# An edge sort whose comparisons read one side from SBUF and one from PSUM, in half-size instructions

### Which function is being tuned?

```python
hp = relu(layernorm(x) @ Wp.T + bp) ** 2
agg = segment_sum(edge_weight[:, None] * hp[src], dst, N) ** 0.5
x = x + h @ W1.T + b1 + agg @ W2.T + b2                  # h is the relu before it was squared
...
e = leaky_relu(a_src[src2] + a_dst[dst2])                # src2, dst2: the unsorted edges, with loops
alpha = softmax of e over the edges of each destination
agg = segment_sum(h[src2] * alpha, dst2, M)
out = x + sum over the top 2 of 4 experts of gate * (gelu(x @ W1[e] + b1[e]) @ W2[e] + b2[e])
```

### What does the change do?

The two sides of each comparison are kept in separate halves: the keys with the compared bit 0 in 512 columns of SBUF, those with it 1 in one bank of PSUM. A stage writes its minima and maxima straight into the two halves that the next stage compares, so each instruction covers half of what it did: four of 256 elements for two of 512, or eight of 128 for four of 256 in the stages of the first nine blocks (k below 10) that don't close a block. Before a turn, and at the end, the stage writes the whole row into SBUF. After a turn only one half is copied out of PSUM. The plan's prices and budgets change too.

```diff
+SORT_BUDGETS = (5.2, 7.0)
...
+        turn_ps = flat[:, 2 * 512:2 * 512 + FC]
+        low_sb = [keys[1][:, i * (FC // 2):(i + 1) * (FC // 2)] for i in range(2)]
+        high_ps = [ps[:, 7, :], ps[:, 2, :]]
...
-            cur = [0]
+            whole = (keys[0], None)
+            state = {"low": whole, "high": whole, "n": 0, "turns": 0}
...
+            def view(place, chosen):
+
+                ap, absent = place
...
+                ap = ap.rearrange(f"p ({' '.join(names)}) -> p {' '.join([f'f{b}' for b in picked] + rest)}", **sizes)
+                for b in picked:
+                    ap = ap[:, chosen[b]]
+                return ap
+
             def swap_stage(k, j):
...
                     if i >= 1:
-                        step(V.tensor_scalar(keys[a], keys[a], sgn[:, i - 1:i], None, ALU.mult))
+                        step(*[V.tensor_scalar(a, a, sgn[:, i - 1:i], None, ALU.mult) for a in parts])
                     if k < ELOG:
-                        step(V.tensor_scalar(keys[a], keys[a], sgn[:, i:i + 1], None, ALU.mult))
...
-                        m = FC // (2 * d)
-                        v = src.rearrange("p (m s i) -> p s m i", m=m, s=2)
-                        w = keys[b].rearrange("p (m s i) -> p s m i", m=m, s=2)
-                        step(V.tensor_tensor(w[:, 0], v[:, 0], v[:, 1], ALU.min),
-                             V.tensor_tensor(w[:, 1], v[:, 0], v[:, 1], ALU.max))
...
+                        step(*[V.tensor_scalar(a, a, sgn[:, i:i + 1], None, ALU.mult) for a in parts])
+                if turns_before(k, j):
+                    turned(bit)
+                low, high, n = state["low"], state["high"], state["n"]
+                ahead = STAGES.index((k, j)) + 1
+                last = ahead == len(STAGES)
+                gather = last or turns_before(*STAGES[ahead])
+                then = None if gather else STAGES[ahead][1] % FLOG
+                to = [whole, whole] if gather else [(low_sb[n % 2], then), (high_ps[n % 2], then)]
+                ops = []
+                for z in range(2 if k < FLOG else 1):
+                    for half in range(2):
+                        for side in range(1 if gather else 2):
+                            at = {bit: 0}
+                            if k < FLOG:
+                                at[k] = z
+                            if not gather:
+                                if at.get(then, side) != side:
+                                    continue
+                                at[then] = side
+                            ops.append(V.tensor_tensor(view(to[side], {**at, bit: half}), view(low, at),
+                                                       view(high, {**at, bit: 1}), (ALU.min, ALU.max)[half ^ z]))
+                step(*ops)
+                state.update(low=to[0], high=to[1], n=n + 1)
...
-            def turned(a):
+            def turned(bit):
...
-                step(V.tensor_copy(keys[a], flat[:, 2 * 512:2 * 512 + FC]))
-                return keys[a]
+                rest = view((turn_ps, None), {bit: 0})
+                low = (low_sb[1], bit)
+                step(V.tensor_copy(view(low, {bit: 0}), rest))
+                state.update(low=low, high=(turn_ps, None), n=0)
...
-    steps, room = [[]], BUDGET
+    steps, room, last = [[]], SORT_BUDGETS[1], None
     for kind, a, b in work:
-        took = {"keys": 8.0, "length": 4.0, "turn": 4.0, "stage": 1.4, "hist": 3.4, "cum": 5.0, "marks": 8.0}[kind]
-        if took > room and steps[-1]:
+        took = {"keys": 8.0, "length": 4.0, "turn": 3.4, "stage": 2.3 if a < FLOG else 1.7, "hist": 3.4, "cum": 5.0, "marks": 8.0}[kind]
+        if (took > room or kind != last and "hist" in (kind, last)) and steps[-1]:
             steps.append([])
-            room = BUDGET
+            room = BUDGET if kind == "hist" else SORT_BUDGETS[len(steps) % 2]
         steps[-1].append((kind, a, b))
         room -= took
+        last = kind
```

More of the change, by code:

```diff
@@ L375, in _ @@
             sp.wait_ge(key_end, 1)
-            sp.dma_start(key_tab.rearrange("(p t) -> p t", p=P), keys[len(STAGES) % 2]).then_inc(key_st, 16)
+            sp.dma_start(key_tab.rearrange("(p t) -> p t", p=P), keys[0]).then_inc(key_st, 16)
             sp.wait_ge(key_st, 16)
@@ L383, in _ @@
             sp.wait_ge(key_cp, 16 * P)
-            sp.dma_start(keys[1 - len(STAGES) % 2], key_rows).then_inc(fetched, 16)
+            sp.dma_start(keys[1], key_rows).then_inc(fetched, 16)
             def store_x2(n):
@@ L871, in _ @@
                     if kind == "turn":
-                        turn_keys(turns, keys[b])
+                        turn_keys(turns, keys[0])
                         turns += 1
@@ L1168, in row_length @@
                 dve.wait_ge(len_rdy, 1)
+            def view(place, chosen):
+                ap, absent = place
+                names, sizes, picked, above = [], {}, [], FLOG
+                for b in sorted(chosen, reverse=True):
+                    if above - b > 1:
+                        names.append(f"r{b}")
+                        sizes[f"r{b}"] = 1 << (above - b - 1)
+                    if b != absent:
+                        names.append(f"f{b}")
+                        sizes[f"f{b}"] = 2
+                        picked.append(b)
+                    above = b
+                if above:
+                    names.append("r")
+                    sizes["r"] = 1 << above
+                rest = [n for n in names if n[0] == "r"]
+                ap = ap.rearrange(f"p ({' '.join(names)}) -> p {' '.join([f'f{b}' for b in picked] + rest)}", **sizes)
+                for b in picked:
+                    ap = ap[:, chosen[b]]
+                return ap
@@ L1170, in swap_stage @@
             def swap_stage(k, j):
-                a, b = cur[0], 1 - cur[0]
-                d = 1 << j
+                bit = j % FLOG if j >= FLOG else j
                 if j == k - 1 and k > FLOG - 1 and k - FLOG < 8:
                     i = k - FLOG
+                    parts = [state["low"][0]] if state["low"] is state["high"] else [state["low"][0], state["high"][0]]
                     if i >= 1:
-                        step(V.tensor_scalar(keys[a], keys[a], sgn[:, i - 1:i], None, ALU.mult))
+                        step(*[V.tensor_scalar(a, a, sgn[:, i - 1:i], None, ALU.mult) for a in parts])
@@ L1205, in swap_stage @@
-                cur[0] = b
-                if (k, j) == STAGES[-1]:
+                        step(*[V.tensor_scalar(a, a, sgn[:, i:i + 1], None, ALU.mult) for a in parts])
[6 more added lines that the diff above has]
+                then = None if gather else STAGES[ahead][1] % FLOG
@@ L1207, in swap_stage @@
+                step(*ops)
+                state.update(low=to[0], high=to[1], n=n + 1)
+                if last:
                     V.memset(scrap[:, 3:4], 0.0).then_inc(key_end, 1)
-            n_turn = [0]
-            def turned(a):
+            def turned(bit):
                 V.tensor_copy(spread[0:1, 3:4], zeros[0:1, 1:2]).then_inc(key_rdy, 1)
-                n_turn[0] += 1
-                dve.wait_ge(key_tp, n_turn[0])
-                step(V.tensor_copy(keys[a], flat[:, 2 * 512:2 * 512 + FC]))
-                return keys[a]
+                state["turns"] += 1
+                dve.wait_ge(key_tp, state["turns"])
+                rest = view((turn_ps, None), {bit: 0})
+                low = (low_sb[1], bit)
+                step(V.tensor_copy(view(low, {bit: 0}), rest))
+                state.update(low=low, high=(turn_ps, None), n=0)
@@ L1285, in marks @@
                 dve.wait_ge(fetched, 16)
-                k_i = keys[1 - cur[0]].bitcast(I32)
-                t_i = keys[cur[0]].bitcast(I32)
+                k_i = keys[1].bitcast(I32)
+                t_i = keys[0].bitcast(I32)
                 row_end = dve.value_load(row_i[0:1, 1:2], min_val=2 * CH - 1, max_val=FC - 1)
@@ L1619, in unit_needs, with turns_before @@
     return [n for n, (lo, hi) in enumerate(PARTS) if lo <= last < hi][0]
+def turns_before(k, j):
+    return (j >= FLOG and j == k - 1) or (j == FLOG - 1 and k > FLOG)
 def plan_steps():
     work = [("keys", 0, 0), ("length", 0, 0)]
-    cur = 0
     for k, j in STAGES:
-        if (j >= FLOG and j == k - 1) or (j == FLOG - 1 and k > FLOG):
-            work.append(("turn", 0, cur))
+        if turns_before(k, j):
+            work.append(("turn", 0, 0))
         work.append(("stage", k, j))
-        cur = 1 - cur
     work += [("hist", c, 0) for c in range(FC // HIST_CH)]
     work += [("cum", 0, 0), ("marks", 0, 0)]
-    steps, room = [[]], BUDGET
+    steps, room, last = [[]], SORT_BUDGETS[1], None
     for kind, a, b in work:
-        took = {"keys": 8.0, "length": 4.0, "turn": 4.0, "stage": 1.4, "hist": 3.4, "cum": 5.0, "marks": 8.0}[kind]
-        if took > room and steps[-1]:
+        took = {"keys": 8.0, "length": 4.0, "turn": 3.4, "stage": 2.3 if a < FLOG else 1.7, "hist": 3.4, "cum": 5.0, "marks": 8.0}[kind]
```

(4 more changed lines are left out.)

### What did one profiled run look like?

The page is one execution under the profiler, slowest core; times in us unless marked ns, Lnnn a source line. Parts: engine busy times, 40 slices in busy tenths (PEclk is TensorE's granted clock), DMA queues, the critical chain, the costliest instruction groups (busy, mean ns, idle before and its releaser), DMA issues.

```text
span 2461.7 us, 23452 instructions
## 1 busy us (share of the span) xinstructions
PE 1526.9 (62%) x6750; PEld 1092.4 (44%) x6750; DVE 1174.5 (48%) x3188; ACT 357.9 (15%) x573; POOL 1703.4 (69%) x1750
## 2 busy tenths in 40 slices
PE   3655565556544454333669999999958787875000
PEld 2444454445544444333555565656534444543000
DVE  8587666777989884222571212121211212121498
ACT  2200000000000000000232323232313222221000
POOL 1477777777777777777477777777777777777520
PEclk8765666666666665555789999999978888988555
DMA  8121111112222211111362222222212211222756
GB/s 216 59 91 46 49 50 49 51 49 58 56 54 55 62 53 50 52 52 51 72 165 47 51 48 52 46 52 46 53 16 52 46 34 35 52 53 47 231 215 215
DMA packets 144579, 174.45 MB, mean 71 GB/s; under 512 B 61232, under 2 KB 113468, under 8 KB 144375
## 3 DMA queue, kind: packets, MB, share of 16 engines
q0 software_dynamic: 55424, 65.19, 12.4%
q1 hardware_dynamic: 76139, 76.27, 10.0%
q10 hardware_dynamic: 12940, 32.09, 3.8%
HBM read 114.64 MB, written 59.31 MB: 71 GB/s over the span
## 4 chain that ended last, share of the span: by engine, by line
POOL 67%; issue 22%; DVE 6%; PE 2%; SPq 1%; DMA 1%; DVEq 0%; ACT 0%; POOLq 0%; ACTq 0%
POOL ring L477 33%; POOL big_h L518 31%; DVE big_x L1596 2%; POOL adst_edge L508 2%; PE ps L767 1%; SPq L329 1%; PE ps L911 1%; POOL big_h L538 0%; DVE st L1040 0%; PE ps L757 0%; DMA big_h<-carry_tab 0%; DVE big_t L1076 0%; DVEq L1596 0%; DMA carry_tab<-big_h,carry_idx 0%; DVE ring L1067 0%
## 5 line engine op out<-in xcount | busy, mean ns | idle before, releaser
L477 POOL DMA_INDIRECT ring<-hp_tab,g_cols x832 | 824.3, 991 | 270.5 <-issue 265.6
L518 POOL DMA_INDIRECT big_h<-src_tab,s_src x800 | 766.1, 958 | 243.8 <-issue 243.8
L841 PE MATMUL ps<-ring 128*128 128x128 f32 x1664 | 381.6, 422 | 534.3 <-issue 335.4
L841 PEld LDWEIGHTS ps<-ring 128*128 128x128 f32 x1664 | 355.6, 325 | 553.6 <-issue 533.3
L946 PE MATMUL ps<-big_t,big_x 128*128 (+1 forms) x896 | 386.6, 589 | 132.2 <-ACT big_x L666 123.1
L958 PE MATMUL ps<-big_x 128*112 128x256 f32 x1792 | 441.4, 389 | 10.8 <-ACT big_x L666 10.8
L1428 DVE TENSOR_TENSOR big_h<-big_h 128x128 f32<-128x128 f32 x25 | 7.9, 317 | 791.0 <-DMA big_h<-src_tab,s_src 791.0
L958 PEld LDWEIGHTS ps<-big_x 128*112 128x112 f32 x1792 | 304.7, 177 | 105.5 <-issue 21.4
L946 PEld LDWEIGHTS ps<-big_t,big_x 128*128 128x128 f32 x896 | 180.8, 207 | 306.1 <-issue 230.0
L1130 DVE TENSOR_SCALAR ring<-iota_row,g_cols 128x128 f32<-128x128 f32 x832 | 227.2, 366 | 2.7 <-issue 2.5
L1138 DVE TENSOR_TENSOR big_h<-big_h,ps 128x128 f32 x104 | 30.1, 289 | 267.7 <-PE ps L841 234.0
(11 more groups left out here) (297 smaller groups left out, 1327.4 us busy)
## 6 DMA issues: line engine op xcount, KB each, us to landing
y_tab<-ring ACTq DMA_DIRECT2D x14, 1792.0 KB, 7.7
big_t<-y_tab SPq DMA_DIRECT2D x9, 2048.0 KB, 10.1
ring<-hp_tab,g_cols POOLq DMA_INDIRECT x832
big_h<-src_tab,s_src POOLq DMA_INDIRECT x800
rec_tab<-big_h SPq DMA_DIRECT2D x25, 384.0 KB
big_x<-x SPq DMA_DIRECT2D x7, 896.0 KB, 11.9
big_x<-x_tab SPq DMA_DIRECT2D x1, 6272.0 KB, 21.9
ring<-y_tab SPq DMA_DIRECT2D x3, 2048.0 KB, 10.6
```

The lines of the kernel that those rows point to most:

```text
L477: pool.indirect_dma_start(out=g_ring[:, g % 2, j, :], out_offset=None, in_=hp_tab, in_offset=bass.IndirectOffsetOnAxis(ap=srcT[:, g, j:j + ...
L518: pool.indirect_dma_start(out=rec_in[:, s, j, :], out_offset=None, in_=src_tab, in_offset=bass.IndirectOffsetOnAxis(ap=s_src[:, c * CH + j ...
L841: mm = nc.tensor.matmul(ps[:, s, 0:P], g_ring[:, s, j, :], oh_ring[:, s, j, :], start=(j == 0), stop=(j == ET - 1))
```

### How long did it take before?

| what | value |
| --- | --- |
| median of 3 runs | 2463.31 us (2461.65 to 2466.86) |
| profiled execution: its own time, its span | 2463.46 us, 2461.7 us |
| busy: GpSimd, TensorE, VectorE, ScalarE | 1703.4, 1526.9, 1174.5, 357.9 us |
| chain that ended last | GpSimd 67%, issue 22%, VectorE 6%, TensorE 2% |
| of it, gathers of the first graph (L477), of the second (L518) | 33%, 31% |
| first and last start of a first-graph gather | 94.0 us, 1183.0 us |
| granted TensorE clock, mean | 0.751 |

### What did the forecast say?

GpSimd was taken to set the pace until the last of the first graph's 832 gathers. Of 34 us regained there 31 us were kept, with VectorE's added time costing nothing: 2432 us, between 2418 and 2456.

### What happened to the run time?

The edit saved 1.4% of the run time.

| | before | after |
| --- | --- | --- |
| median | 2465.09 us of 4 runs (2461.65 to 2467.4) | 2430.55 us of 4 runs (2429.35 to 2432.0) |
| ratio, 95% interval | | 0.9862 (0.985 to 0.9874) |
| span of the profiled execution | 2461.7 us | 2430.2 us |
| gathers of the first graph: busy time | 824.3 us | 794.5 us |
| gathers of the first graph: last start | 1183.0 us | 1153.4 us |

The kernel is 1.4% faster. The 832 gathers lost 29.8 us of busy time and the last one starts 29.6 us earlier; the program behind it is 1.9 us shorter (2461.7 - 1183.0 = 1278.7 us before, 2430.2 - 1153.4 = 1276.8 us after). The two profiled executions took 2463.46 and 2432.0 us, 31.5 us apart, so the traces show 3 us less than the medians' 34.5 us. VectorE did more, not less.

A forecast was written before the change was run, and what follows sets the result against it.

The forecast's parts named there:

- two SBUF operands hold the gathers up: In the sort, VectorE instructions reading two SBUF operands slow GpSimd's gathers: 369 in 500 us against 396 in the next 500.
- The size, 31 us: Gathers during the sort: 27 lost at 1.26 us are worth 34 us; 31 us kept, as some work stays SBUF-only.
- nothing behind the gathers takes the gain back: After the first graph's last gather: the same work follows on the same path, so the gathers' earlier end is kept.
- The price: VectorE time added in the sort: 0.32 us on 108 stages, 0.61 us on 45 early ones, at most 62 us.
- The wider plan: Sort over about 60 groups, not some 48: added VectorE time is free while a group stays below about 10.1 us.

### Why was the prediction right?

The main cause of the 34.5 us: VectorE's sort almost nowhere still reads two SBUF operands at once, so it hardly holds up the indirect gathers any more by which GpSimd paces the first 1.18 ms. Their busy time fell from 824.3 to 794.5 us and their last start from 1183.0 to 1153.4 us. With the halves that the change keeps in PSUM put into SBUF, all else as changed, the kernel took 2483.0 us and the gathers 846.1 us.

Point by point:

- That two SBUF operands hold the gathers up was inferred from two stretches with equal VectorE load and unequal numbers of gathers, 369 and 396. It held, and in both directions: with the histogram's second operand moved from PSUM into SBUF, the gathers there became the slow ones, one lasting 7.59 us, and the kernel took 2638.6 us. VectorE's own instruction kept its 2.28 us; only GpSimd waited. The Trainium skill (SBUF — State Buffer, "Who interferes with whom") says that a VectorE instruction with two SBUF inputs contends with a GpSimd instruction that reads SBUF; that gather of 7.59 us agrees. Two operands are not the whole rule, though: in the change a sign flip, one SBUF tensor times a column of signs, still had a gather of 1.48 us beside it.
- The size, 31 us, came from the 27 gathers that the stretch with most of the sort (100 to 600 us) lacked against the next 500 us, less 3 us for work that stays in SBUF. That stretch got back 24 (369 to 393). At 0.944 us each, its gathers had lost 34.2 us before (382.5 - 369 x 0.944) and lose 4.1 us after (375.1 - 393 x 0.944). The last gather starts 29.6 us earlier, and the program ends 31.5 us earlier in the trace; the medians' other 3 us come of which executions were profiled.
- That nothing behind the gathers takes the gain back held: 1278.7 us from the last gather's start to the end before, 1276.8 after.
- The price was given as at most 62 us of VectorE time, from mean durations of single instructions. That bound was far above what happened: VectorE's busy time rose by 13.6 us (1174.5 to 1188.1), and GpSimd's idle time before the gathers stayed at 270.5 and 270.6 us. The bound counted all 153 stages, but by the trace's instruction counts 15 full-row stages keep two instructions of 512 and 9 early ones keep four of 256, which leaves about 52 us. It also added up durations that overlap. Full-row stages take 1.45 us where they took 1.32, since instructions of 256 start 0.33 us apart although each lasts 0.42, and each turn copies 0.69 us where it copied 1.23.
- The wider plan was taken to be what keeps that price off the path. This step was not borne out, as the plan wasn't needed for it: with the half-size stages packed by the old prices the kernel took 2433.5 us, a ratio of 0.9861 to before against 0.9862 with the new ones. On the old kernel the new plan alone took 2470.2 us, 1.002 of before.
- Half-size instructions are what makes room for the two sides, and are no gain in themselves: in SBUF alone they cost the gathers more than whole ones under the same plan did, 846.1 us against the 831.8 us of the old kernel with the new plan alone.

### What carries over to other kernels?

Where GpSimd issues indirect DMAs all the time, count its gathers per stretch and compare what VectorE reads in each: here equal VectorE load with 27 fewer gathers pointed to operands, not to load. If a bank of PSUM is free, try giving VectorE's two-operand work one operand there, even at the price of more instructions: here 13.6 us more VectorE work, off the path, bought 29.8 us of gather time. Price a row of short instructions by the distance between their starts, not by their durations.

### What did the runs show of the hardware?

- The hold-up for each microsecond of two-SBUF VectorE work varies widely. With both operands in SBUF, the histogram's 223.6 us (128 instructions of 2.28 and 1.21 us) held gathers up for 204.7 us, 0.92 for each. The sort's 214 us before (instructions of 0.42 and 0.69 us) were worth 29.8 us, 0.14 for each; the same instructions in the old kernel with the new plan 37.3 us, 0.17; and its 208 us in half-size ones, mostly of 0.29 and 0.42 us, 51.6 us, 0.25. So it follows neither busy time nor instruction length in one line; whether length, the gaps between dependent stages or the histogram's broadcast operands set it was not tried.
- VectorE's instructions did not get longer: the histogram's larger one had a mean of 2280 ns with two SBUF operands and 2282 with one, beside gathers of up to 7.65 us. The gather of 7.59 us had even started 0.02 us before the first of them.
- A PSUM operand or result cost VectorE nothing here: 423 ns for 256 elements read from SBUF and PSUM and written to PSUM, 424 with all three in SBUF.
